# A gated two-expert convolution layer on one core: the router's four one-column products made into one of four columns, and the next-to-last shared products moved ahead of the projections

## The chip, the cores and the metric

The kernel runs on one core of a Trainium2 chip. The metric is the device time of one execution in microseconds (us). The time before is 1753.57 us, the median of 3 runs (1753.20 to 1753.87).

## The reference

For each of 16 images of 256 channels by 64 by 64 pixels, the first 128 channels go through a shared branch, and the last 128 through two of four experts that a router picks:

```python
h = silu(dwconv3(x_s, sw_dw) * s1 + b1)
out_s = silu(conv1x1(h, sw_pw) * s2 + b2)
g = silu(mean(x_d, axis=(2, 3)) @ rw1.T + rb1)         # the router: 128 -> 16 -> 4
topw, topi = top_k(softmax(g @ rw2.T + rb2), 2)
# each chosen expert: 1x1 conv to 256, silu, 3x3 depthwise conv, silu, 1x1 conv to 128, + x_d
out_d = sum_over_experts(gate * expert(x_d))
out = conv1x1(concat(out_s, out_d), pw) * bn_s + bn_b + x
```

All data is float32.

## The kernel before

An image is cut into 4 chunks of 16 rows (1024 pixels), so that there are 64 steps k = 0 to 63 (`STEPS`, `LAST` = 63). Each step does this, spread over the engines:

- TensorE (PE): four `expand` products (two blocks of 128 hidden channels for each of two experts), a tiled depthwise conv of the shared branch (`sconv`, writes `mm` from `x_slot`) and one of the fourth expert block (`conv`, from `h_slot`), `proj` (the sum of four blocks of `h2`, in two halves of 512 pixels, half 1 first), `spw` (the shared 1x1 product, from `h2s`), and `final` for the two halves m = 0, 1 of the output channels (two products from `out_s`, two from `out_d`).
- ScalarE (ACT) evicts most of them through Silu: `expand`, `sconv` and `conv` in four parts each, and `spw` into `out_s` (`shared_out`). It makes the products of taps for GpSimd (`prod`), and `expert` writes `h2`.
- VectorE (DVE) does the taps of two blocks in PSUM (`acc0`, `acc1`), and evicts `proj` (`out_d`, one instruction for each half) and `final` (`x_res` for m = 0, `x_d` for m = 1).
- GpSimd (POOL) adds the tap products of a third block and does the small arithmetic of the router.
- SyncE (SP) issues every DMA. `unshuffle_conv` and `unshuffle_sconv` each issue four DMAs that put the evicted conv back in the order of channels (`h2`, block 3, and `h2s`). The first of `unshuffle_conv(k)` waits until `proj(k-1)` has read `h2`; `unshuffle_sconv(k)` stands behind it in SP's order.

The order of each engine's work is written out: a list for the first steps (`PE_FIRST` and the like), then a list of (item, lag) that is gone through for each k (`PE_ORDER` and the like). `program()` strings them together, and `ENDING` names items of the last step that are left out of it. The products of PE take turns in two PSUM buffers, `mm0` and `mm1`: a group waits until the one two places before it in PE's order is drained (`plan_psum`, `drained`). So an item that changes place changes buffers and waits with it. `proj` begins its half 1 when half of an older conv is evicted (`second_bank`), `spw` waits for all of it.

The router works once an image. ACT sums each of the four chunks into a column of `xsum` (an `accum_out`). The router's products for the image 9 steps ahead are guests in `proj`: they are issued after the second product of half 1, into a column of half 0 of the same PSUM buffer. ACT reads them in `router_hidden` into `hid`, and half 0 of `proj` starts only when `hid` is written. The first two images (k = 3, 7) are handled in `PE_FIRST` ahead of this; the other 14 are guests. At the very end `proj_last` and `final_last` take the place of `proj` and `final` for k = 63, with `acc0` and `acc1` as PSUM buffers of the final products, and the output leaves in halves.

Of the kernel before, what the change touches and what calls it, by code (L numbers as in the profile page):

```python
# [10 lines left out]
ACT = mybir.ActivationFunctionType  # L11
# [4 lines left out]
E, K, R = 4, 2, 16  # L16
CHUNKS = 4
# [5 lines left out]
LAST = STEPS - 1  # L23
# [46 lines left out]
S_RW1 = S_SBN + 2 + 2 * PARTS  # L70
# [13 lines left out]
BELOW = 6  # L84
PRODS = 3

EARLY = 1
LAST_BLOCKS = (1, 3, 2, 0)


N_DVE, N_POOL = 7, 32
# [122 lines left out]
def last_chunk(k):  # L214
    return k % CHUNKS == CHUNKS - 1


def guest(name, k):

    return k >= AHEAD[name]  # L220


def program(first, order):


    yield from first
    done, lags = set(first), [item[-1] for item in order]
    for k in range(-max(lags), STEPS - min(lags)):
        for *name, lag in order:
            c = k + lag  # L230
            if not 0 <= c < STEPS or (*name, c) in done or name[0] in ROUTER and not last_chunk(c):
                continue
            if (*name, c) in ENDING:
                continue
            if (*name, c) == ("proj", LAST):
                yield ("spw", LAST)
            if name[0] not in AHEAD or not guest(name[0], c):
                yield (*name, c)

ENDING = {("spw", LAST), *((name, m, LAST) for name in ("final", "store") for m in range(2))}


def plan_psum():


    order = list(program(PE_FIRST, PE_ORDER))
    return {g: (n % 2, order[n - 2] if n >= 2 else None) for n, g in enumerate(order)}  # L250


def moe_conv_kernel(nc, x, xs, experts, shared, out):
    with ExitStack() as ctx:
        def sb(name, shape, dt=F32):
            return ctx.enter_context(nc.sbuf_tensor(name, [P, *shape], dt))

        def sem(name):
            return ctx.enter_context(nc.semaphore(name))
# [18 lines left out]
        stat = sb("stat", [S_LEN])  # L278
# [3 lines left out]
        warm = sb("warm", [1])  # L282
        xsum = sb("xsum", [CHUNKS])
        hid = sb("hid", [1])
        logit = sb("logit", [E])
        lmax = sb("lmax", [1])
        zed = sb("zed", [E])
# [57 lines left out]
        pe_router = sem("pe_router")  # L345
# [5 lines left out]
        act_sconv = sem("act_sconv")  # L351
        act_outs = sem("act_outs")
        act_sum = sem("act_sum")
        act_hid = sem("act_hid")
        act_zsilu = sem("act_zsilu")
        pool_route = sem("pool_route")
# [27 lines left out]
        def small(name, k):  # L384

            return mm[plan[("proj", k - AHEAD[name]) if guest(name, k) else (name, k)][0]]
# [8 lines left out]
        def natural(t, o):  # L395

            return t.rearrange("p (o q m x) -> p o q m x", o=2, q=2, m=PAIRS)[:, o]
# [9 lines left out]
        def _(sp):  # L407
# [112 lines left out]
            for name, *arg, k in program(SP_FIRST, SP_ORDER):  # L520
                if name == "load_stat":
                    load_stat(*arg)
                elif name == "load_xd":
                    load_xd(k)
                elif name == "load_sum":
                    load_sum(k)
                elif name == "load_res":
                    load_res(k)
                elif name == "load_slots":
                    load_slots(k)  # L530
                elif name == "fill_slots":
                    fill_slots(k)
                elif name == "unshuffle_conv":
                    unshuffle_conv(k)
                elif name == "unshuffle_sconv":
                    unshuffle_sconv(k)
                elif name == "store":
                    store(k, *arg)
                elif name == "fetch":
                    fetch_expert(k, *arg)  # L540
# [12 lines left out]
        def _(pool):  # L553
# [114 lines left out]
            for name, *arg, k in program(POOL_FIRST, POOL_ORDER):  # L668
                if name == "add":
                    add(k, *arg)  # L670
                elif name == "route":
                    route(k, *arg)
# [3 lines left out]
        def _(act):  # L676
# [15 lines left out]
            def router_hidden(k):  # L692
                i_static = k // CHUNKS
                act.wait_ge(pe_router, i_static + 1)
                if i_static >= 1:
                    act.wait_ge(pe_logit, i_static)
                nc.scalar.activation(hid[0:R, :], small("router", k)[0:R, 0:1], ACT.Silu,
                                     bias=stat[0:R, S_RB1:S_RB1 + 1], scale=1.0 / (H * W)).then_inc(act_hid, 1)

            def router_silu(k):  # L700
# [257 lines left out]
        def _(pe):  # L958
            def drained(group, second_bank=False):


                name, *rest = plan[group][1]
                s, value = drain[name](*rest)
                if second_bank and name in ("conv", "sconv"):
                    value -= PARTS // 2
                return s, value
# [82 lines left out]
            def final_last(m, half=None):  # L1049


                ps = acc[m][:].rearrange("p y w -> p (y w)")
                if half is None:
                    pe.wait_ge(act_h2[m], LAST + 1)
                    pe.wait_ge(act_outs, LAST + 1)
                    for n in range(2):
                        nc.tensor.matmul(ps[:, HALF * n:HALF * (n + 1)], pw_s[:, 0, P * m:P * (m + 1)],  # L1057
                                         out_s[:, HALF * n:HALF * (n + 1)], start=True, stop=False)
                else:
                    pe.wait_ge(dve_outd, 2 * LAST + 2 - half)  # L1060
                    cols = slice(HALF * half, HALF * (half + 1))
                    nc.tensor.matmul(ps[:, cols], pw_s[:, 1, P * m:P * (m + 1)], out_d[:, cols],
                                     start=False, stop=True).then_inc(pe_final[m], 1)

            def proj_last():

                k, par = LAST, (LAST // CHUNKS) % 2
                ps = mm[plan[("proj", k)][0]]
                pe.wait_ge(*drained(("proj", k)))
                final_last(EARLY)  # L1070
                for half in (1, 0):
                    cols = slice(HALF * half, HALF * (half + 1))
                    for n, b in enumerate(LAST_BLOCKS):
                        if b != PE_BLOCK:
                            pe.wait_ge(act_h2[b], k + 1)
                            mmul = nc.tensor.matmul(ps[:, cols], proj_w[:, par, b // 2, P * (b % 2):P * (b % 2 + 1)],  # L1076
                                                    h2[:, b, cols], start=(n == 0), stop=(n == BLOCKS - 1))
                            continue
                        pe.wait_ge(h2n_in, 16 * PARTS * (k + 1))
                        for o in range(2):  # L1080
                            src = natural(h2[:, b], o)[:, :, PAIRS // 2 * half:PAIRS // 2 * (half + 1), :]
                            dst = ps[:, cols].rearrange("p (m o x q) -> p o q m x", o=2, q=2, x=CPAIRS)[:, o]
                            nc.tensor.matmul(dst, proj_w[:, par, b // 2, P * (b % 2):P * (b % 2 + 1)], src,
                                             start=False, stop=False)
                    mmul.then_inc(pe_proj, 1)
                    if half == 1:
                        final_last(1 - EARLY)
                for half in (1, 0):
                    for m in range(2):
                        final_last(m, half)  # L1090
# [22 lines left out]
            def router(k):  # L1113
                if not guest("router", k) and plan[("router", k)][1]:
                    pe.wait_ge(*drained(("router", k)))
                pe.wait_ge(act_sum, k + 1)
                for c in range(CHUNKS):
                    mmul = nc.tensor.matmul(small("router", k)[0:R, 0:1], stat[:, S_RW1:S_RW1 + R], xsum[:, c:c + 1],  # L1118
                                            start=(c == 0), stop=(c == CHUNKS - 1))
                mmul.then_inc(pe_router, 1)  # L1120

            def logits(k):

# [31 lines left out]
def build(nc):  # L1155
    x = nc.dram_tensor("x", (B, C, H, W), F32, kind="ExternalInput").ap()
    xs = nc.dram_tensor("xs", (B, CHUNKS, P, TGROUPS, PAIRS, SLOT_W), F32, kind="ExternalInput").ap()
    experts = [nc.dram_tensor(f"experts{s}", (E, P, n), F32, kind="ExternalInput").ap()
               for s, n in enumerate((X_LEN0, X_LEN1))]
    shared = nc.dram_tensor("shared", (P, S_LEN), F32, kind="ExternalInput").ap()  # L1160
    out = nc.dram_tensor("out", (B, C, H, W), F32, kind="ExternalOutput").ap()
    moe_conv_kernel(nc, x, xs, experts, shared, out)
# [103 lines left out]
```

## Time and profile before

| | |
|---|---|
| median of 3 runs | 1753.57 us |
| the profiled execution's own time | 1752.03 us |
| its span in the profile | 1750.2 us |
| PE busy | 1704.2 us, 97% |
| ACT busy | 1574.5 us, 90% |
| DVE busy | 1563.3 us, 89% |
| POOL busy | 1306.3 us, 75% |
| DMA queue q1, share of 16 engines | 76.2% |
| granted PE clock, mean | 0.998 |

The times of the trace count from the span's start. One program matmul on float32 stands in the trace as two passes, and each pass as a weight load (PEld) and a matmul (PE). A group of four passes, such as one 128x1024 product, takes 1.72 us when it follows other matmuls. The ends of matmuls are modelled, so that starts are safer to subtract than ends.

### The profile page before, as it was taken

The page shows a single profiled execution, that of the slowest core. Times are in us where ns is not written, and L with a number is a line of the kernel's source. Part 1 is how long each engine was busy: PE and PEld are TensorE (multiplying, and loading weights), DVE is VectorE, ACT ScalarE, POOL GpSimd, SP SyncE. Part 2 cuts the span into 40 slices and gives each one's busy share as a digit, 9 for nine tenths or more (in the row PEclk, how much of TensorE's full clock was granted, in tenths as well). Part 3 has the DMA queues.
Part 4 walks back from the last instruction along what each step waited for, and adds up shares of the span by engine and source line. Part 5 has one row for each costly group of instructions (what it writes and reads, how often), then busy time and mean ns, then how long its engine had stood idle before and what let it go on. Part 6 is the DMA issues. An engine that isn't in the chain of part 4 may idle for free.

```text
span 1750.2 us, 33579 instructions
## 1 busy us (share of the span) xinstructions
PE 1704.2 (97%) x11688; PEld 795.1 (45%) x11688; DVE 1563.3 (89%) x1462; ACT 1574.5 (90%) x1890; POOL 1306.3 (75%) x1028
## 2 busy tenths in 40 slices
PE   4899999999999999999999999999999999999997
PEld 2344444444444444444444444444444444444443
DVE  4888999999899998989998999998999989999995
ACT  6999999999999999989999999999999999898883
POOL 3778777777778778778787777777787787777773
PEclk9999999999999999999999999999999999999999
DMA  5576769778788778779787797787787787796683
GB/s 215 163 219 201 242 187 256 226 220 247 217 222 251 232 204 245 230 209 266 205 235 236 207 257 229 224 239 223 215 252 224 205 249 232 197 255 189 188 232 109
DMA packets 207097, 387.28 MB, mean 221 GB/s; under 512 B 23120, under 2 KB 154192, under 8 KB 198736
## 3 DMA queue, kind: packets, MB, share of 16 engines
q1 hardware_dynamic: 206928, 385.12, 76.2%
q8 instruction: 94, 1.54, 0.4%
q14 instruction: 75, 0.61, 0.1%
HBM read 181.61 MB, written 67.11 MB: 142 GB/s over the span
## 4 chain that ended last, share of the span: by engine, by line
PE 95%; ACT 2%; DVE 1%; issue 1%; DMA 1%; POOL 0%; SPq 0%; ACTq 0%; DVEq 0%; POOLq 0%
PE mm L1038 25%; PE mm L975 24%; PE mm L1100 24%; PE mm L989 13%; PE mm L1013 6%; DVE acc L877 1%; ACT h L720 1%; DMA x_d<-x 0%; PE mm L1127 0%; PE mm L1076 0%; DMA sel<-experts 0%; PE mm L1118 0%; ACT prod L748 0%; PE acc L1057 0%; ACT h_rows L726 0%
## 5 line engine op out<-in xcount | busy, mean ns | idle before, releaser
L561 POOL TENSOR_TENSOR part_sum<-part_sum,prod 128x1008 f32<-128x1008 f32 (+3 forms) x512 | 1188.0, 2320 | 382.8 <-ACT prod L748 364.7
L877 DVE SCALAR_TENSOR_TENSOR acc<-h,sel,acc 128x1008 f32<-128x1008 f32 (+3 forms) x1024 | 1239.1, 1258 | 16.1 <-ACT acc L758 10.6
L748 ACT ACTIVATE prod<-h,sel 128x1008 f32<-128x1008 f32 (+3 forms) x512 | 575.7, 1125 | 0.0
L975 PE MATMUL mm<-x_d,sel 128*128 128x512 f32 x1024 | 484.5, 598 | 9.8 <-DMA sel<-experts 8.3
L1038 PE MATMUL mm<-h,proj_w 128*128 128x512 f32 x1008 | 456.9, 602 | 0.2 <-ACT h L720 0.2
L975 PEld LDWEIGHTS mm<-x_d,sel 128*128 128x128 f32 x1024 | 195.4, 192 | 257.2 <-issue 220.4
L1038 PEld LDWEIGHTS mm<-h,proj_w 128*128 128x128 f32 x1008 | 184.4, 190 | 223.9 <-issue 202.4
L720 ACT ACTIVATE h<-mm,sel 128x1024 f32<-128x1024 f32 x192 | 230.3, 1200 | 53.8 <-PE mm L975 51.2
L1100 PE MATMUL mm<-out_s,pw_s 128*128 128x512 f32 x504 | 237.3, 593 | 2.9 <-ACT out_s L798 2.8
L1100 PE MATMUL mm<-out_d,pw_s 128*128 128x512 f32 x504 | 236.9, 593 | 0.0
L780 ACT ACTIVATE conv_out<-mm,sel 128x256 f32<-128x256 f32 x256 | 143.0, 560 | 20.8 <-PE mm L989 16.3
L896 DVE SCALAR_TENSOR_TENSOR out_d<-x_d,gate_sum,mm 128x512 f32<-128x512 f32 x126 | 94.1, 747 | 74.9 <-PE mm L1038 74.9
L771 ACT ACTIVATE h<-acc,sel 128x1024 f32<-128x1024 f32 x128 | 153.7, 1201 | 7.4 <-DVE acc L877 4.6
L1100 PEld LDWEIGHTS mm<-out_s,pw_s 128*128 128x128 f32 x504 | 94.6, 189 | 125.0 <-issue 66.8
L1100 PEld LDWEIGHTS mm<-out_d,pw_s 128*128 128x128 f32 x504 | 95.9, 190 | 120.4 <-issue 120.4
L989 PE MATMUL mm<-h_slot,sel 64*32 64x256 f32 x4096 | 130.6, 377 | 10.2 <-issue 4.3
L789 ACT ACTIVATE sconv_out<-mm,stat 128x256 f32<-128x256 f32 x256 | 129.3, 559 | 1.8 <-PE mm L989 1.7
L989 PE MATMUL mm<-x_slot,stat 64*32 64x256 f32 x4096 | 125.3, 379 | 0.2 <-ACT h L720 0.2
L1013 PE MATMUL mm<-h2s,stat 128*128 128x512 f32 x256 | 120.4, 593 | 0.0
L726 ACT ACTIVATE h_rows<-mm,sel 128x512 f32<-128x512 f32 x128 | 93.3, 781 | 25.0 <-PE mm L975 25.0
L909 DVE SCALAR_TENSOR_TENSOR x_res<-mm,fbias,x_res 128x1024 f32<-128x1024 f32 x63 | 80.9, 1284 | 34.5 <-PE mm L1100 34.5
L798 ACT ACTIVATE out_s<-mm,stat 128x1024 f32<-128x1024 f32 x64 | 77.2, 1206 | 35.1 <-PE mm L1013 35.0
(78 smaller groups left out, 890.4 us busy)
## 6 DMA issues: line engine op xcount, KB each, us to landing
x_slot<-xs SPq DMA_DIRECT2D x64, 1056.0 KB, 5.1
h_slot<-h_rows SPq DMA_DIRECT2D x512, 132.0 KB, 10.0
x_d<-x SPq DMA_DIRECT2D x64, 512.0 KB, 7.5
x_res<-x SPq DMA_DIRECT2D x64, 512.0 KB, 8.4
h2s<-sconv_out SPq DMA_DIRECT2D x256, 128.0 KB, 6.7
h<-conv_out SPq DMA_DIRECT2D x256, 128.0 KB, 8.3
out<-x_res SPq DMA_DIRECT2D x63, 512.0 KB, 9.1
out<-x_d SPq DMA_DIRECT2D x63, 512.0 KB, 9.7
```

The lines of the kernel that those rows point to most:

```text
L561: nc.gpsimd.tensor_tensor(total, total, prod[:, (n - 1) % PRODS, rows, x0:x1], ALU.add).then_inc(pool_add, 1)
L720: nc.scalar.activation(h[:, b, ROWS * c:ROWS * (c + 1), :].rearrange("p y w -> p (y w)"), src, ACT.Silu, bias=bias, scale=scale).then_inc( ...
L748: nc.scalar.activation(dst[:, r0 - ROWS * c:r1 - ROWS * c, x0:x1], h[:, POOL_BLOCK, r0 + dy:r1 + dy, x0 + dx:x1 + dx], ACT.Copy, scale=wei ...
L771: nc.scalar.activation(h2[:, b, :], src.rearrange("p y w -> p (y w)"), ACT.Silu, bias=weights(par, b // 2, X_B2 + b % 2), scale=weights(pa ...
L780: nc.scalar.activation(conv_out[:, j, :], mm[plan[("conv", k)][0]][:, QUARTER * j:QUARTER * (j + 1)], ACT.Silu, bias=weights(par, 1, X_TB ...
L789: nc.scalar.activation(sconv_out[:, j, :], mm[plan[("sconv", k)][0]][:, QUARTER * j:QUARTER * (j + 1)], ACT.Silu, bias=stat[:, S_TB + j:S_ ...
L877: nc.vector.scalar_tensor_tensor(dst, src, w, dst, ALU.mult, ALU.add).then_inc(dve_tap[b], 1)
L975: mmul = nc.tensor.matmul(ps[:, HALF * n:HALF * (n + 1)], weights(par, b // 2, X_EXP + P * (b % 2), P), x_d[:, par, ROWS * c + ROWS // 2 * ...
L989: mmul = nc.tensor.matmul(ps[32 * gc:32 * (gc + 1), at:at + QUARTER], w[rows, 32 * (2 * g + d):32 * (2 * g + d + 1)], slots[rows, g, :, d: ...
L1013: mmul = nc.tensor.matmul(columns(ps[:, HALF * o:HALF * (o + 1)]), stat[:, S_SPW:S_SPW + P], natural(h2s[:], o), start=True, stop=True)
L1038: mmul = nc.tensor.matmul(dst, proj_w[:, par, b // 2, P * (b % 2):P * (b % 2 + 1)], src, start=(b == 0), stop=(b == BLOCKS - 1))
L1100: mmul = nc.tensor.matmul(ps[:, HALF * n:HALF * (n + 1)], pw_s[:, half, P * m:P * (m + 1)], src[:, HALF * n:HALF * (n + 1)], start=(half = ...
```

## The change

Three things are edited. (1) The router's four products of one column, added up in PSUM, become one product of four columns; ACT adds the four columns with a Copy that has an `accum_out`, waits for that, and then does the Silu. (2) `spw(62)` stands ahead of `proj(62)` on PE, and `shared_out(62)` ahead of `expert(1, 63)` on ACT. (3) In `proj_last` both `final_last` products from `out_s` stand behind half 1, where one of them stood ahead of it.

```diff
-EARLY = 1
+FIRST_OUT = 1
@@ program()
-            if (*name, c) == ("proj", LAST):
-                yield ("spw", LAST)
+            yield from AHEAD_OF.get((*name, c), ())
@@
-ENDING = {("spw", LAST), *((name, m, LAST) for name in ("final", "store") for m in range(2))}
+AHEAD_OF = {("proj", LAST - 1): [("spw", LAST - 1)], ("proj", LAST): [("spw", LAST)],
+            ("expert", FIRST_OUT, LAST): [("shared_out", LAST - 1)]}
+ENDING = {*sum(AHEAD_OF.values(), []), *((name, m, LAST) for name in ("final", "store") for m in range(2))}
@@ router_hidden(k)
-                nc.scalar.activation(hid[0:R, :], small("router", k)[0:R, 0:1], ACT.Silu,
+                nc.scalar.activation(hid_terms[0:R, :], small("router", k)[0:R, 0:CHUNKS], ACT.Copy,
+                                     accum_out=hid_sum[0:R, :]).then_inc(act_hid_sum, 1)
+                act.wait_ge(act_hid_sum, i_static + 1)
+                nc.scalar.activation(hid[0:R, :], hid_sum[0:R, :], ACT.Silu,
@@ proj_last()
-                final_last(EARLY)
...
                     if half == 1:
-                        final_last(1 - EARLY)
+                        for m in range(2):
+                            final_last(m)
@@ router(k)
-                for c in range(CHUNKS):
-                    mmul = nc.tensor.matmul(small("router", k)[0:R, 0:1], stat[:, S_RW1:S_RW1 + R], xsum[:, c:c + 1],
-                                            start=(c == 0), stop=(c == CHUNKS - 1))
-                mmul.then_inc(pe_router, 1)
+                nc.tensor.matmul(small("router", k)[0:R, 0:CHUNKS], stat[:, S_RW1:S_RW1 + R], xsum[:], start=True, stop=True
+                                 ).then_inc(pe_router, 1)
```

At the end of PE's order, before the change, after the convs of step 63 (`x_slot` into `mm1`, `h_slot` into `mm0`): `proj(62)`, then `spw(62)` (from `h2s`), `final(62)`, `spw(63)`, and `proj_last`.

```order
L989 MATMUL mm0<-h_slot,sel1 32x256 x32
L1038 MATMUL mm1<-h2,proj_w 128x512 x3
L1038 MATMUL mm1<-h2,proj_w 128x2x256
L1038 MATMUL mm1<-h2,proj_w 128x512 x3
L1038 MATMUL mm1<-h2,proj_w 128x2x256
L1013 MATMUL mm0<-h2s,stat 128x2x256 x2
L1100 MATMUL mm1<-out_s,pw_s 128x512 x2
L1100 MATMUL mm1<-out_d,pw_s 128x512 x2
L1100 MATMUL mm0<-out_s,pw_s 128x512 x2
L1100 MATMUL mm0<-out_d,pw_s 128x512 x2
L1013 MATMUL mm1<-h2s,stat 128x2x256 x2
L1057 MATMUL acc1<-out_s,pw_s 128x512 x2
```

The same place of the change (its lines are numbered some seven higher):

```order
L996 MATMUL mm0<-h_slot,sel1 32x256 x32
L1020 MATMUL mm1<-h2s,stat 128x2x256 x2
L1045 MATMUL mm0<-h2,proj_w 128x512 x3
L1045 MATMUL mm0<-h2,proj_w 128x2x256
L1045 MATMUL mm0<-h2,proj_w 128x512 x3
L1045 MATMUL mm0<-h2,proj_w 128x2x256
L1107 MATMUL mm1<-out_s,pw_s 128x512 x2
L1107 MATMUL mm1<-out_d,pw_s 128x512 x2
L1107 MATMUL mm0<-out_s,pw_s 128x512 x2
L1107 MATMUL mm0<-out_d,pw_s 128x512 x2
L1020 MATMUL mm1<-h2s,stat 128x2x256 x2
L1082 MATMUL mm0<-h2,proj_w 128x512
```

`spw(62)` now stands first and writes `mm1`, which the conv from `x_slot` wrote before it; `proj(62)` writes `mm0`. Behind `spw(63)` the half 1 of `proj_last` comes at once.

On ACT the last steps before the change are the end of the evictions of the convs of step 63 with tap products between them, then `expert(1, 63)` (`h2<-acc1`), `shared_out(62)`, the two other `expert` items and `shared_out(63)`.

```order
L780 ACTIVATE conv_out<-mm0,sel1 128x256
L748 ACTIVATE prod<-h,sel1 128x15x63
L771 ACTIVATE h2<-acc1,sel0 128x1024
L798 ACTIVATE out_s<-mm0,stat 128x2x8x64
L771 ACTIVATE h2<-acc0,sel0 128x1024
L771 ACTIVATE h2<-part_sum,sel1 128x1024
L798 ACTIVATE out_s<-mm1,stat 128x2x8x64
```

After the change:

```order
L787 ACTIVATE conv_out<-mm0,sel1 128x256
L755 ACTIVATE prod<-h,sel1 128x15x63
L805 ACTIVATE out_s<-mm1,stat 128x2x8x64
L778 ACTIVATE h2<-acc1,sel0 128x1024
L778 ACTIVATE h2<-acc0,sel0 128x1024
L778 ACTIVATE h2<-part_sum,sel1 128x1024
L805 ACTIVATE out_s<-mm1,stat 128x2x8x64
```

`shared_out(62)` has moved ahead of `expert(1, 63)`, which waits for the whole of `proj(62)`.

## Rows read from the trace of the kernel before

**Rows 1.** The page, the chain that ended last, by engine.

```profile
PE 95%; ACT 2%; DVE 1%; issue 1%; DMA 1%; POOL 0%; SPq 0%; ACTq 0%; DVEq 0%; POOLq 0%
```

**Rows 2.** Windows: stretch, length, busy us (instructions) by engine, PEclk, DMA share, GB/s.

```profile
128.00:1507.00 1379.00, 1376.83 (x9490) 643.61 (x9490) 1262.12 (x1182) 1276.82 (x1535) 1060.35 (x832) 1.00 0.79 228
```

**Rows 3.** Timeline of PE at one router, and all router products (duration min/median/max).

```profile
128.00 0.35 PE L1118 MATMUL mm<-xsum,stat 128*16 128x1 f32 x8
128.28 0.70 PE L1038 MATMUL mm<-h,proj_w 128*128 128x512 f32 x1
...
L1118 PE MATMUL mm<-xsum,stat x128: 163/163/178, 10.6 to 1507.7; 128*16 128x1 f32 x128
```

**Rows 4.** Waits of PE from 130 to 1680 us: total, times, longest.

```profile
PE mm L989 <- issue: 2.4, 5, 1.2
```

**Rows 5.** Timeline of ACT around the last router: start, us, [idle before <-releaser].

```profile
1506.72 1.13 ACT L748 ACTIVATE prod<-h,sel 128x1008 f32<-128x1008 f32 x1
1507.94 0.25 ACT L697 ACTIVATE hid<-mm,stat 16x1 f32<-16x1 f32 x1
...
1515.01 1.20 ACT L720 ACTIVATE h<-mm,sel 128x1024 f32<-128x1024 f32 x1 [0.40 <-PE mm L975]
```

**Rows 6.** Timeline of PE behind the last router.

```profile
1507.83 5.42 PE L1038 MATMUL mm<-h,proj_w 128*128 128x512 f32 x12
```

**Rows 7.** Timeline of ACT in the first microseconds: two sums over x.

```profile
8.97 0.19 ACT L689 ACTIVATION_READ_ACCUMULATOR x_sum<-x_d 128x1 f32 x1
9.28 1.06 ACT L689 ACTIVATE x_sum<-x_d 128x1024 f32<-128x1024 f32 x1
```

**Rows 8.** Windows, columns as above, while the first weights of the experts load.

```profile
17.00:18.00 1.00, 0.00 (x0) 0.00 (x0) 0.16 (x1) 0.00 (x0) 0.59 (x3) 1.00 1.00 410
```

**Rows 9.** Timeline of ACT behind the second image's router.

```profile
36.78 1.46 ACT L726 ACTIVATE h_rows<-mm,sel 128x512 f32<-128x512 f32 x2 [0.26 <-PE mm L975]
```

**Rows 10.** The chain that ended last, in order of time, at the end.

```profile
1710.47 1.96 PE mm L989 x64
1712.43 7.07 PE mm L1038 x16
...
1721.25 1.21 ACT out_s L798
...
1722.60 7.11 PE mm L1100 x16
1729.71 1.73 PE mm L1013 x4
...
1732.81 1.96 PE acc L1057 x4
...
1743.36 3.45 PE acc L1062 x8
```

**Rows 11.** Timeline of ACT at the end.

```profile
1712.99 0.55 ACT L789 ACTIVATE sconv_out<-mm,stat 128x256 f32<-128x256 f32 x1
...
1714.47 0.55 ACT L780 ACTIVATE conv_out<-mm,sel 128x256 f32<-128x256 f32 x1
...
1717.78 1.09 ACT L748 ACTIVATE prod<-h,sel 128x945 f32<-128x945 f32 x1
```

**Rows 12.** Timeline of SP, and issue to landing of h2s for steps 63 and 62.

```profile
1719.60 2.82 SPq L467 DMA_DIRECT2D h<-conv_out  x4
1722.61 2.46 SPq L467 DMA_DIRECT2D h2s<-sconv_out  x4
...
DMA to landing us min/median/max: 2.0/2.0/2.0
...
DMA to landing us min/median/max: 3.1/3.4/3.6
```

**Rows 13.** Timeline of DVE at the end.

```profile
1720.79 3.70 DVE L877 SCALAR_TENSOR_TENSOR acc<-h,sel,acc 128x960 f32<-128x960 f32 x3
1726.32 1.28 DVE L909 SCALAR_TENSOR_TENSOR x_res<-mm,fbias,x_res 128x1024 f32<-128x1024 f32 x1 [1.82 <-PE mm L1100]
```

More of the change, by code:

```diff
@@ L284, in moe_conv_kernel @@
         hid = sb("hid", [1])
+        hid_terms = sb("hid_terms", [CHUNKS])
+        hid_sum = sb("hid_sum", [1])
         logit = sb("logit", [E])
@@ L353, in moe_conv_kernel @@
         act_sum = sem("act_sum")
+        act_hid_sum = sem("act_hid_sum")
         act_hid = sem("act_hid")
```

## Prediction

> **What bounds the kernel now.** I read the chain of work that ended last first: 95% of it is PE [rows 1]. Then the busy time of the long middle stretch, from 128 to 1507 us: PE works 1376.83 of 1379.00 us at the full granted clock, while ACT (1276.82), DVE (1262.12) and POOL (1060.35) each leave over 100 us idle [rows 2]. So in the middle a microsecond taken from PE is a microsecond of the span, and one put on ACT is free as long as it fits in one of ACT's gaps. What little PE waits there (2.4 us in 5 places, ended by nothing that the profile shows) stands inside the tiled convs [rows 4]. Last I followed the chain through the end, where PE does stop: twice it waits for ACT to evict a shared product, once behind `spw(62)` and once behind `spw(63)` [rows 10]. The change touches both the middle (the router) and this end.
>
> **The router on PE.** Before, eight passes stand in a row. They start at 128.00 us and the next product at 128.28; the row lasts 0.35 us with the last pass's 0.163 in it, so the passes follow each other every (0.35 - 0.163) / 7 = 0.027 us, and what is left, 0.28 - 7 x 0.027 = 0.09, is the way from the last pass to the next weights [rows 3]. The change leaves two passes. Six are gone: 6 x 0.025 to 0.027, say 0.15 us. Four columns instead of one is nothing: a pass of 512 columns takes 0.43 us (1.72 us for four), so three more columns are 0.003 us. 128 rows of such passes in the trace are 16 routers; 14 of them are guests in `proj` in the PE-bound stretch, so 14 x 0.15 = 2.1 us. The bounds: below, 14 x 6 x 0.02 = 1.7 us, if the first passes of a group are what costs; above, everything between the two starts, 14 x 0.28 = 3.9 us, which would need two passes that cost nothing. I take 2.1, since the spacing is a plain division of one row.
>
> The Trainium skill, TensorE: Matmul & The Clock Gate, section Wait — 56ns, not 53.3ns?, gives two floors for small matmuls: about 25 ns start to start, and about 62 ns for each MATMUL when the sequencer's microcode decodes them. By the second this term would be 14 x 6 x 0.062 = 5.2 us (an estimate from that page), and the trace speaks against it: its spacing is 0.027 us.
>
> **The router on ACT.** The trace has no Copy with accumulation on 16x4. Its nearest row is the sum over x: the read of the accumulator starts at 8.97 us and the next instruction, which waits for it, at 9.28, so read and self-wait are 0.31 us [rows 7]. In front stands a small activation like `hid`'s own, 0.25 us [rows 5], of which a follower sees 0.15 (the sums of rows 7 hand over 0.1 us before they end). So `hid` starts 0.15 + 0.31 = 0.46 us later behind the same start. Two things could suffer. First, half 0 of `proj` waits for `hid`. After the change the copy can start when the previous `prod` lets go and PE's pass has ended, near 1507.8 us, `hid` starts near 1508.25 and ends near 1508.5. Half 0 comes four passes of 0.43 us plus the exposed load (0.1) behind 1507.83, and its weights are wanted one pass earlier, so at 1509.2, or 1509.05 after the change [rows 5, 6]. The cover is 0.5 us; without it PE would wait 14 times. Second, what is queued behind on ACT: `conv_out` parts and `prod`, all 0.46 us later. The next `expand` eviction had waited 0.40 us for PE at 1515.01, which swallows nearly all of it [rows 5]. I cost the middle at nothing on ACT.
>
> **The start.** The first router is on a pure chain of latencies: 0.46 later on ACT, 0.16 sooner on PE, 0.30 us in all. But it leads to the DMA of the experts' weights, and the DMA engines are full at that time (share 1.00, 410 GB/s in the microsecond in which that DMA is issued) [rows 8]: with loads queued ahead, it lands when the bytes are through. I take 0 and keep 0.30. The second image's `hid` stands in ACT's queue while the pipeline fills, where nothing on PE need hide it; the next gap, 0.26 us at 36.78 [rows 9], leaves 0.46 - 0.26 = 0.2 us. Start: +0.2, bounds 0 and 0.76.
>
> **The end.** All times here are those of the chain. Before, the wait behind `spw(62)` is 1722.60 - (1712.43 + 7.07 + 1.73) = 1.37 us and brings 0.24 of exposed load with it (7.11 instead of 4 x 1.72 = 6.88); the one behind `spw(63)` is 1732.81 - 1731.44 = 1.37 with 0.24 likewise [rows 10]. Together 3.2 us that can go. After the change:
> - `spw(62)` waits for all four parts of the shared conv; the last is evicted at 1712.99 + 0.55 = 1713.54 [rows 11], and PE needs 0.14 us to follow (from 1721.25 + 1.21 to 1722.60) [rows 10]. It starts at 1713.68 instead of running on at 1712.43: a new wait of 1.25 us. It ends at 1715.64. `proj(62)` needs two parts of `conv_out`, ready at 1715.02 [rows 11], and ends at 1715.64 + 6.88 = 1722.52, where before it ended at 1719.50.
> - `shared_out(62)` runs at 1718.8 behind the last `prod` [rows 11] and is done at 1720.0, so `final(62)` follows at once and ends at 1729.40. DVE's `out_d` comes behind half 0 at 1722.5, then three taps of 3.6 us in all, `x_res` from 1726.8 to 1728.1 [rows 13]: in time.
> - What is late next is `h2s` of step 63. SP starts `unshuffle_conv(63)` when `proj(62)` is read, 0.10 us behind it, and the four `h2s` DMAs are issued by 1722.61 + 2.46 = 1725.07, the last one from about 1724.5, 4.9 us behind SP's start at 1719.60; it lands after 2.0 [rows 12]. Before, this was 1726.5, with `spw(63)` at 1729.71 and 3 us in hand. Now it is 1722.52 + 0.10 + 4.9 + 2.0 = 1729.5, plus 0.14: `spw(63)` starts at about 1729.7, a new wait of 0.3 us and 0.24 of load.
> - Behind it no wait is left: 1731.7 + 4 x 3.44 = 1745.4 against 1743.36 + 3.45 = 1746.8 before. `out_s` is evicted under half 1.
>
> End: -1.4 us. Its bounds hang on the landing. For step 62, with other transfers about, the same DMAs took 3.4 us [rows 12], which would make it 0.0; if they land at once, it is -1.9.
>
> **Sum.** -2.1 + 0.2 - 1.4 = -3.3 us. The profiled execution would go from 1752.03 to 1748.7; the runs' median lies 1.5 above that execution, so 1753.57 - 3.3 = 1750.3 us. A change of 0.2% (3.5 us) is about what a measurement of this kernel tells from none, so the forecast lies just short of that.
>
> **Rivals.**
> (a) Both parts arrive as sized, within 1 us: 0.62.
> (b) A wait takes the place of the removed one: `h2s` lands as late as in step 62, or the start shows its 0.76 us, or both. Speaks for it: 0.3 us of wait is in my own sum already. Against: the DMA queue is nearly empty there. -2.1 + 0.2 + 0 = -1.9, with the start's bound -1.3: 1751.7 to 1752.3. Chance 0.17.
> (c) A pass costs more of the path than its spacing: by 0.35 / 8 = 0.044 us a pass [rows 3] the term is 3.7 us, by its bound 3.9, and the sum is -5.1, 1748.5. The waits in the convs [rows 4] may also shrink or grow by about 1 us, since the stream of passes ahead of them gets shorter and nothing shows what ends them. Chance 0.16. The second floor of the Trainium skill's page lies beyond this: its 5.2 us (an estimate) would give 1747.2, and I give it no chance of its own, since 0.044 is the most that the row allows.
> (d) Slower: `hid` comes too late for half 0 at each of the 14 guests. It decides once copy, read, wait and Silu take over 0.5 us more than the 0.7 that I count, and costs 14 us for each further microsecond: to end 3.5 us slower the four must take (3.5 + 3.3) / 14 = 0.49 us beyond that cover, 1.7 us in all, 1757. No row speaks for it: read and wait are 0.31 in rows 7. Chance 0.05, half of it over 0.2% slower.
>
> The range holds (a), the near part of (b) and (c): 1748.5 to 1752.3. Faster by over 0.2% means under 1750.06: somewhat under half of (a), and (c): 0.27 + 0.15 = 0.42. Slower 0.03, the rest 0.55.
>
> **What would show it.** In the changed profile a guest router should be two passes with the next product 0.13 us behind its start; `hid` should start about 0.45 us behind the copy's start, and PE should show no wait ended by `hid`. At the end PE should wait about 1.2 us for `sconv_out` ahead of `spw(62)`, not at all ahead of `final(62)`, a few tenths ahead of `spw(63)`, and not ahead of `final_last`. I am wrong if ACT's 0.46 us shows up on PE in the middle, if the `h2s` DMAs land later, or if the waits inside the convs move by more than a microsecond.

## The result: the change made the kernel slower

| | before | change |
|---|---|---|
| median of 9 runs | 1753.87 us (1751.16 to 1756.09) | 1759.66 us (1757.67 to 1764.40) |
| ratio to before, 95% interval | | 1.0037 [1.0025, 1.0049] |
| the profiled execution's own time | 1752.03 us | 1761.56 us |
| its span | 1750.2 us | 1759.8 us |

The forecast was 1750.3 us, so it missed by 9.4 us and on the wrong side. The two things that were costed came out as costed. First the router on PE, in the timeline of the changed kernel, to be held against [rows 3]:

```profile
133.18 0.20 PE L1124 MATMUL mm<-xsum,stat 128*16 128x4 f32 x2
133.31 1.98 PE L1045 MATMUL mm<-h,proj_w 128*128 128x512 f32 x4
```

The next product starts 0.13 us behind the router's, where it was 0.28: 0.15 us for each of the 14 guests. On ACT, the last guest router (compare [rows 5]):

```profile
1518.22 1.13 ACT L755 ACTIVATE prod<-h,sel 128x1008 f32<-128x1008 f32 x1
1519.29 0.16 ACT L701 ACTIVATE hid_terms<-mm 16x4 f32<-16x4 f32 x1
1519.36 0.18 ACT L701 ACTIVATION_READ_ACCUMULATOR hid_terms<-mm 16x1 f32 x1
1519.58 0.29 ACT L704 ACTIVATE hid<-hid_sum,stat 16x1 f32<-16x1 f32 x1
```

`hid` starts 0.29 us behind the copy (0.46 was reckoned), and PE has no wait for it in the middle. The chain that ended last, at the end (compare [rows 10]):

```profile
1721.54 2.03 PE mm L996 x64
...
1724.06 0.56 ACT sconv_out L796
1724.62 0.04 issue
1724.67 1.98 PE mm L1020 x4
1726.65 6.88 PE mm L1045 x16
...
1738.56 2.02 DMA h2s<-sconv_out
1740.58 0.14 issue
1740.71 1.95 PE mm L1020 x4
1742.67 0.86 PE mm L1082 x2
...
1752.98 3.45 PE acc L1069 x8
```

From the last conv's start to the end of the last product it is 1756.43 - 1721.54 = 34.89 us, against 1746.81 - 1710.47 = 36.34 before: -1.45 us, where -1.4 was forecast.

The loss is elsewhere. PE's waits from 130 to 1690 us, where [rows 4] have 2.4 us in 5 places:

```profile
PE mm L996 <- issue: 9.3, 9, 2.5
```

The longest stands in the middle of a conv. The timeline of PE there:

```profile
1138.44 1.96 PE L996 MATMUL mm<-x_slot,stat 64*32 64x256 f32 x64
1140.19 1.46 PE L996 MATMUL mm<-h_slot,sel 64*32 64x256 f32 x34
1144.09 1.09 PE L996 MATMUL mm<-h_slot,sel 64*32 64x256 f32 x30 [2.45 <-issue]
```

All 64 passes have the same operands, weights and PSUM buffer, and nothing is waited for between the 34th and the 35th. (Before, the same conv ran from 1132.61 to 1134.48 without a stop.) There is also a loss near 126 us, in the fill of the pipeline:

```profile
126.51 3.67 PE L996 MATMUL mm<-h_slot,sel 64*32 64x256 f32 x64 [3.77 <-issue]
130.11 3.14 PE L1045 MATMUL mm<-h,proj_w 128*128 128x512 f32 x4
```

and the windows over it (columns as in [rows 2]):

```profile
124.00:128.00 4.00, 1.49 (x32) 1.00 (x40) 3.96 (x5) 0.48 (x2) 1.68 (x2) 0.71 1.02 380
128.00:132.00 4.00, 4.00 (x50) 1.63 (x31) 1.96 (x2) 1.73 (x3) 0.00 (x0) 0.50 0.18 72
```

Before, PE waited 1.89 us there, the conv took 1.96 and the four passes 1.99. After the wait of 3.77 us the granted clock is 0.50, the 1.2 GHz level, and the same work takes 1.71 and 1.15 us longer. The balance of the two profiles: +6.9 (waits in the convs), +1.9 and +2.9 (at 126 us), +0.4 (start), -2.1, -1.45, in all +8.6 of the 9.6 us between the spans. The rest is waits under 0.3 us, which the view leaves out.

### The profile page after: what moved, and what is told of

It is laid out like the page before. It is cut to its first block, busy times and chain, and to the rows that moved or that the text cites. A ratio compares the mean times of both kernels' runs of the same rounds, so it can differ in the third digit from the quotient of the medians.

```text
span 1759.8 us, 33420 instructions
## 1 busy us (share of the span) xinstructions
PE 1706.3 (97%) x11592; PEld 793.4 (45%) x11592; DVE 1563.1 (89%) x1462; ACT 1579.0 (90%) x1922; POOL 1307.3 (74%) x1028
## 4 chain that ended last, share of the span: by engine, by line
PE 94%; ACT 2%; issue 2%; DVE 1%; DMA 1%; SPq 0%; POOL 0%; ACTq 0%; DVEq 0%; POOLq 0%
PE mm L1045 25%; PE mm L982 24%; PE mm L1107 24%; PE mm L996 13%; PE mm L1020 6%; DVE acc L884 1%; ACT h L727 1%; DMA x_d<-x 0%; ACT prod L755 0%; PE mm L1132 0%; PE mm L1082 0%; ACT h_rows L733 0%; DMA sel<-experts 0%; ACT sconv_out L796 0%; SPq L471 0%
## 5 line engine op out<-in xcount | busy, mean ns | idle before, releaser
L996 PEld LDWEIGHTS mm<-h_slot,sel 64*32 64x32 f32 x4096 | 86.0, 107 | 54.8 <-issue 29.4
```

Of the source, the lines that this page charges most:

```text
L996: mmul = nc.tensor.matmul(ps[32 * gc:32 * (gc + 1), at:at + QUARTER], w[rows, 32 * (2 * g + d):32 * (2 * g + d + 1)], slots[rows, g, :, d: ...
```

## Theories, and the first four kernels

Three theories stood. **S**, the stream: the change takes 12 instructions out of each of 16 routers, 192 of PE's 24114 (a program matmul on float32 is four: two weight loads, two passes; all counts here are of PE's records in the traces), and PE stops where its next instructions have not come. **A**, ScalarE: its longer chain in the router costs time. **D**: one late landing (`h_slot`, 126 us) and what follows.

**e1_router_alone** has only the router's part of the diff.

> Only the router part of the change; the order of the end is that of before. Theory S (instruction stream): the change takes 192 instructions out of PE's stream (12 an image), so that the places where one 16 KB block of instructions ends and the next must be there move against the tiled convs, where PE uses up 128 instructions in 1.8 us; stalls inside the convs grow from about 2.4 to 9 us. Then this kernel is slower than the changed one by the 1.4 us that the end gives: about 1761 us, with the convs' waits (ended by nothing shown) near 9 us from 130 to 1690 us. Rival A (ScalarE): the added Copy and self-wait make the tiled convs' inputs late; then the same 1761, but the waits would be ended by ACT or a DMA. Rival D (a landing): the 4.8 us lost near 122 us (a late DMA into h_slot and a clock dip behind it) is chance of single executions; then it comes and goes between runs whatever the kernel.

Measured: 1764.68 us, 1.0055 [1.0041, 1.0068], 3.7 us more than S had said; the view of waits has 10.7 us of `<- issue` in 10 places, none ended by ACT or a DMA. **e2_order_alone** has only the new order.

> Only the order of the end (spw(62), shared_out(62), final_last); the router is that of before. PE's stream has the same number of instructions as before. S: 1.4 us faster than before, 1752.4 us, conv waits as before (2.4 us). A: the same. D: the same, with the landing at 122 us on either side.

Measured: 1753.31 us, 0.9995 [0.9986, 1.0004]. The loss belongs to the router. The waits of its profiled execution (4.0 us in 10 places, the longest 0.7) are 1.6 us above those of before, so some of this changes without the router. **e3_refilled** is the whole change, with 12 instructions that do nothing put back into each router:

```diff
@@ router(k), behind the product (guests: 4 each behind the first three blocks of half 0)
+                    for _ in range(FILL):
+                        pe.sem_inc(pe_filler, 1)      # nobody waits for pe_filler
```

> The whole change, and 12 increments of an otherwise unused semaphore on PE at each router (behind the first three products of half 0 of proj, where 0.86 us of matmul covers four of them), so that PE's stream is as long as before at every conv. S: conv waits go back to about 2.4 us and the time to 1753.9 - 2.1 - 1.4 = 1750.4 us, up to 1752 if the increments cost some of their 0.05 us. A: stays at about 1759.7, since ScalarE's work is that of the change. D: between, with the landing at 122 us deciding.

Measured: 1753.85 us, 0.9991 [0.9982, 1.0000]. ACT's chain is still there, and the loss is gone. But S had said 1750.4 to 1752 and waits near 2.4 us, and missed both: the profiled execution, the longest of its eleven, has 6.2 us in 8 places. So this kernel speaks against A, and not for the size that S gave. **e4_before_96** is the kernel before with 96 such increments at the very start of PE's stream.

> The kernel before, with 96 increments of an unused semaphore at the start of PE's stream, where PE waits some 8 us for the first sums anyway. All work, order and waits are those of before; only the blocks of 256 instructions end 96 instructions earlier in the program. S: the conv waits change (to anything from 0 to 20 us) and the time with them, by over 2 us either way. A and D: the time of before, 1753.9 us, within 1 us.

Measured: 1767.01 us, 1.0079 [1.0066, 1.0093]. The increments delay the first router by 5.0 us (15.60 against 10.58 us), 3.4 of which remain at 60 us, and the other 11.4 us of the 14.8 between the spans come later: waits in convs, at 131.38, 190.51 and 1147.25 us among them, and stretches below the full clock behind two. So the same work in the same order costs 0.8% more once it is shifted in the stream. S stands, A falls.

## What PE waits for

The page's third part has one line on instructions (packets, MB, share of the DMA engines). Before the change:

```profile
q8 instruction: 94, 1.54, 0.4%
```

After it:

```profile
q8 instruction: 93, 1.52, 0.4%
```

(e3_refilled has 94 again.) 1.54 MB in 94 packets are 16 KB each, and 24114 records / 94 are about 256 each: PE's instructions come in blocks of 256 by DMA. I numbered PE's records in each trace by their starts, from 0. **Every** stop of over 0.3 us inside a conv between 135 and 1690 us, in all fourteen traces of this document, falls at a number of the form 256 n + 193. One remainder in all of them is what the edge of a block would give; why it is 193 the traces don't show. The wait at 1144.09 above is number 15553 = 60 x 256 + 193.

The view of waits shows these stops too small. It counts from the modelled end of the last pass, 0.38 us behind its start, while passes in a conv start every 0.03 us. From record to record the stops of over 0.3 us in the convs (135 to 1690 us) add up to 6.8 us in 12 places before the change and to 13.8 in 12 places after it. The difference, 7.0 us, is the 6.9 of the view.

The view of the DMA queues of the changed kernel, from 1126.4 us (PE began the block before at 1126.76) to 1141.7:

```profile
q1 hardware_dynamic: 2571, 3.11, 86.5%
```

And from 1141.7 to 1144.1:

```profile
q1 hardware_dynamic: 89, 0.74, 81.5%
q8 instruction: 1, 0.02, 2.4%
```

No block is fetched for 15.3 us, while 3.11 MB of data go through the same engines. The fetch starts at 1141.77, PE has run out at 1141.27, and goes on at 1144.09, 2.32 us behind the fetch's start. Data in the way is not the whole of it, though. Part of that stretch, from 1135.1 to 1136.7 us:

```profile
DMA packets 0, 0.00 MB, mean 0 GB/s; under 512 B 0, under 2 KB 0, under 8 KB 0
```

PE had begun the block before 8 us earlier, the DMA engines were empty, and the fetch didn't start.

Two numbers then decide over each edge: how long PE takes over the 256 instructions before it, and how late the fetch starts. In products of 512 columns 256 instructions last over 50 us. In the two tiled convs, which are 256 passes and loads in 3.6 us, they don't: the blocks that end inside a conv last 3.6 to 25 us in the changed kernel's trace. Where the edges lie in the convs follows from the instruction count: four steps have 1506 instructions with a router in them before the change, 1494 after, so each removed instruction shifts all later edges by one.

The Trainium skill, Runtime: NRT & Kernel Launch, section Instruction fetch mechanics, gives the same blocks (16 KiB, 256 instructions, fetched by the engine's own DMA queue while it executes the page before), and says that the cost of crossing a block's boundary is mostly hidden. The block size agrees with the traces here; "hidden" does not: 9.3 us of waits stand at such edges.

## Kernels that set where the edges lie

Four kernels put filler where PE waits anyway. The scaffold (e5; `PAD[k]` increments are given out, up to four behind each product of `expand`, between the shared convs of steps k-1 and k):

```diff
+PAD = {1: 16, 2: 14, 3: 16, **{k: (8, 8, 13, 13)[k % 4] for k in range(4, 62)}}
@@ expand(k, b), in the loop over the two halves
+                    fill()
@@ the PE loop, behind shared_conv(k)
+                    due[0] = PAD.get(k + 1, 0)
```

With it each step has 384 instructions, so two steps are three blocks, and "an edge at p" means that in every other step a block ends p instructions behind the first of the shared conv (and p + 128 or p - 128 in the others).

> The whole change, with PE's stream of instructions brought into step with its blocks of 256: semaphore increments that nobody waits for (8, 8, 13 and 13 in four steps, 46 ahead of the fourth), spread behind the expanding products, make every step 384 instructions, so that in the convs of every step a block ends 14 or 142 instructions behind the first product of the shared conv, and never in the stretch from 150 on in which all stalls of the five traces so far lie. Theory S (PE waits inside the convs for its next block of instructions, and the change moved the places): the waits inside the tiled convs fall from 9.3 us after the change and 2.4 us before it to under 1.5 us, and what the fillers cost is hidden behind PE's waits of those stages; 1746 us (1743 to 1750). Theory A (ScalarE's longer chain in the router costs time) says no gain over the change: 1757 to 1762 us. Theory D (the late landing of h_slot at 126 us alone) says 1755 to 1757 us, if that landing comes back to 124 us, as the waits in the convs are then no matter of position.

> The same as the kernel with the blocks in step, with 50 more increments ahead of the fourth step, so that a block ends 220 instructions behind the first product of the shared conv in every other step (30 of them) and 92 behind it in the others. Theory S: a wait in conv(k) in nearly each of those 30 steps, each 0.3 to 2.5 us, 10 to 40 us in all: 1765 us (1757 to 1785). Theories A and D: no difference to the kernel with 14 and 142, within 1 us, since the work and the number of instructions are the same but for 50.

> The whole change, with the 192 instructions that it removes from PE put back as 24 increments ahead of the second step and 12 ahead of every fourth, spread behind the expanding products, where PE waits anyway (the third run put them into the router itself). From the second step on, each shared conv starts at the instruction number that it has in the kernel before. Theory S: waits in the convs as before the change (2.4 us by the profile, 2 to 4), and the change shows what was predicted for it: before less 2.1 and 1.4, 1751.1 us (1749 to 1753). Theory A: as the change, 1757 to 1762. Theory D: 1755 to 1757.

**e8_act_part** has the new order and ACT's part, while PE keeps four products:

```diff
-                nc.tensor.matmul(small("router", k)[0:R, 0:CHUNKS], stat[:, S_RW1:S_RW1 + R], xsum[:], start=True, stop=True
-                                 ).then_inc(pe_router, 1)
+                for c in range(CHUNKS):
+                    mmul = nc.tensor.matmul(small("router", k)[0:R, c:c + 1], stat[:, S_RW1:S_RW1 + R], xsum[:, c:c + 1],
+                                            start=True, stop=True)
+                mmul.then_inc(pe_router, 1)
```

> The order of the change and ScalarE's part of the router (sum of four columns, the read of the accumulator, the wait and the second activation), while PE keeps four products of one column, into four columns, so that its stream is as long as before. Theory S: 1753.3 us as the order alone gave (1752 to 1755): ScalarE's 0.27 us more is hidden. Theory A: 14 routers by up to 0.3 us, and what they trigger, so 1757 to 1764. Theory D: between them, if the fourth column or the later start moves the landing of h_slot.

| kernel | PE's records | median us | ratio, 95% | waits in the convs <-issue (total, times, longest) |
|---|---|---|---|---|
| before | 24114 | 1753.17 | 1 | 2.4, 5, 1.2 |
| change | 23923 | 1759.66 | 1.0037 [1.0025, 1.0049] | 9.3, 9, 2.5 |
| e5, edges at 14/142 | 24573 | 1741.53 | 0.9922 [0.9907, 0.9937] | none |
| e6, edges at 220/92 | 24623 | 1765.36 | 1.0056 [1.0039, 1.0073] | 12.7, 10, 1.9 |
| e7, refilled under cover | 24127 | 1750.61 | 0.9983 [0.9972, 0.9994] | 4.6, 5, 2.3 |
| e8, ACT's part | 24115 | 1751.41 | 0.9988 [0.9979, 0.9997] | 2.1, 4, 0.8 |

(The before of the first row is that of these four; the change's ratio is to its own.) e5 came out 1.5 us below its range, the others within theirs or within 0.6 us of it. In e6 the time came as written, but not the places: the expectation had a wait in nearly each of 30 steps, the view has 10, and from record to record there are 15 stops of over 0.3 us, 18.5 us in all (e5 has none). e5 and e6 differ by 50 instructions that do nothing, ahead of the fourth step, and by 23.8 us. e7 puts the edges back to where they are before the change and comes out at 1750.61 us; the forecast for the change was 1750.3. e8 shows ACT's part hidden. PE's waits in e5, from 135 to 1690 us:

```profile
PE mm L1118 <- ACT out_s L807: 1.4, 1, 1.4
PE mm L1007 <- DVE x_d L918: 0.9, 1, 0.9
```

The same view of e6:

```profile
PE mm L1007 <- issue: 12.7, 10, 1.9
```

One of the ten in e6's timeline, 45 passes into the second conv (2 x (64 + 45) = 218 instructions in, the weight loads counted):

```profile
1029.55 1.96 PE L1007 MATMUL mm<-x_slot,stat 64*32 64x256 f32 x64
1031.31 1.49 PE L1007 MATMUL mm<-h_slot,sel 64*32 64x256 f32 x45
1034.39 1.05 PE L1007 MATMUL mm<-h_slot,sel 64*32 64x256 f32 x19 [1.60 <-issue]
```

## What makes the fetch late, and what the change is worth without it

**e9_before_in_step**: the kernel before, with the scaffold.

> The kernel before, with the same kind of fillers (0, 4, 13 and 13 in four steps, 22 ahead of the fourth), so that its blocks of instructions end 14, 138 or 142 behind the first product of the shared conv. It tells what the change is worth when neither kernel waits for instructions in its convs. Theory S: the change in step took 1741.5 us; its two gains, 2.1 us from the routers and 1.4 us at the end, are missing here: 1745 us (1743.5 to 1747), and under 1.5 us of waits in the convs. If the gain of the kernel in step came from something in the change itself, this one stays near 1753 us.

Measured: 1744.48 us, 0.9942 [0.9928, 0.9955], and no wait in the convs:

```profile
PE mm L1000 <- DVE x_d L911: 0.9, 1, 0.9
```

The change in step (e5) has 0.9922, so with the edges out of the way it is worth 0.0020, 3.5 us; 3.3 were forecast. (The two were compared with different runs of before, and their intervals overlap; the gain rests on the medians, 2.95 us apart, and on the runs themselves, 1739.55 to 1742.26 and 1743.71 to 1744.79, which don't overlap. e12 below, another version of the change without stops, was compared with the same runs of before as e9: 0.9914 against 0.9942, 4.6 us.)

**e10_small_sel** is e6 with small loads of the experts' weights (16 columns of them, after the first two images):

```diff
+                n = None if i_static < 2 else 16
-                sp.dma_start((sel0, sel1)[s][:, par, :],
-                             experts[s][bass.ds(e, 1), :, :].rearrange("a p l -> (a p) l")).then_inc(sel_in[par][s], 16)
+                sp.dma_start((sel0, sel1)[s][:, par, 0:n],
+                             experts[s][bass.ds(e, 1), :, 0:n].rearrange("a p l -> (a p) l")).then_inc(sel_in[par][s], 16)
```

> The kernel with a block's end at 220, but the experts' weights are loaded whole only for the first two images; after that 16 columns of them are (so the output is computed with old weights). In the kernel with whole loads the waits in the convs of 1.3 to 2.1 us come in eight places, about 1.3 us after SyncE issued those loads (sel, 0.93 MB). Theory S with the fetch standing behind the data in the DMA queues: those eight waits fall to 0.5 us or less, 9 to 13 us in all, 1754 us (1750 to 1757). If the fetch is late for another reason than the data (a fixed delay after it is asked for, or SyncE's own issues), the waits stay and the time is 1763 to 1766 us.

Measured: 1753.58 us, 0.9998 [0.9988, 1.0007], 11.8 us less than e6. The waits in its convs:

```profile
PE mm L1008 <- issue: 2.0, 7, 0.5
```

None over 0.5 us is left; the longest were 1.9. The data of `sel` is what made the long ones of those waits long. It isn't what made the fetches late at all: in six of those eight places the fetch starts 8.6 to 8.8 us behind the start of the block before in e10, and 9.8 to 10.6 in e6 (from the records).

**e11_small_stores** is e6 with stores of 2 of each 16 rows.

```diff
-                dst = out[k // CHUNKS, P * m:P * (m + 1), ROWS * c:ROWS * (c + 1), :]
+                dst = out[k // CHUNKS, P * m:P * (m + 1), ROWS * c:ROWS * c + 2, :]
```

> The kernel with a block's end at 220, but each store of the output but the last writes 2 of its 16 rows or so (the rest of the output is left unwritten): 0.9 MB less of the 6.6 MB that a step moves. It takes data away at the start of the busy stretch, some 20 us ahead of the conv. Theory S with the fetch behind the data: the queues drain about 2 us earlier and the waits in the convs shrink, the eight long ones least, since the sel loads are issued late: 5 us of 17 or more, 1758 us (1750 to 1762). If only what is issued just ahead of the fetch counts: 1763 to 1766 us, no change.

Measured: 1763.07 us, 1.0046 [1.0031, 1.0062]: 2.3 us less than e6 with overlapping intervals, and the view of waits has 11.1 us in 12 places against 12.7 in 10. My version of the theory, by which any byte taken from the busy stretch brings the fetch forward, missed: the stores are issued some 20 us ahead of the conv, and taking them away did little. (A step moves 6.1 MB by the profile's page, 387.28 MB in 64 steps, not the 6.6 of the expectation.)

**e12_at_180** is e6 with 40 more increments at the beginning (`PAD = {1: 60, 2: 26, 3: 50, ...}`).

> As the kernel with a block's end at 220, with 40 more increments in the first steps, so that the end lies 180 instructions behind the first product of the shared conv (and 52 in the other steps). In the convs 256 instructions take 3.6 us, so PE asks for the block 0.56 us earlier. Theory S with a fetch that starts when the queues drain, whatever PE does: each wait is 0.56 us longer, in 15 to 30 places: 8 to 17 us more, 1775 us (1771 to 1785). If the fetch starts a fixed time after PE enters a block, nothing changes: 1764 to 1768 us.

Measured: 1739.85 us, 0.9914 [0.9899, 0.9929]. This missed by 35 us, and both answers that I had written down were wrong. Its waits over the 1555 us:

```profile
PE mm L1118 <- ACT out_s L807: 1.4, 1, 1.4
PE mm L1007 <- DVE x_d L918: 0.9, 1, 0.9
```

The traces tell why. The DMA queues of e12, for the same block as the one at 1034.39 in e6, from 1003.9 (PE began the block before at 1003.81) to 1014.1:

```profile
q1 hardware_dynamic: 1972, 2.86, 108.8%
```

And from 1014.1 to 1014.6:

```profile
q1 hardware_dynamic: 183, 0.17, 104.4%
q8 instruction: 1, 0.02, 14.0%
```

The fetch starts at 1014.27, with the data engines full before and after, 10.5 us behind the start of the block before. So it doesn't wait until they are empty. In e6 the block before began at 1021.74, the fetch started at 1032.06, 10.3 us later, and in the 10.3 us 2.19 MB of data went by. The DMA queues of e6 from 1021.6 to 1032.0:

```profile
q1 hardware_dynamic: 1682, 2.19, 80.4%
```

In this pair the delay is the same; what differs is how soon PE is through with the block. At 180 the block before begins 76 instructions ahead of the convs, long products most of them, and lasts 17.8 us (1003.81 to 1021.57); at 220 it begins 36 ahead of them and lasts 10.7 us (1021.74 to 1032.42). Delay and 2.3 us for the fetch itself are 12.8 and 12.7 us: in time in the one, 2.0 us late in the other, which is the gap of 1.97 us between the two passes' starts at 1032.42 and 1034.39. Over all fourteen profiles, from 100 us on, the rule "PE stops for over 0.25 us when the fetch's start + 2.35 us comes over 0.25 us behind the start of its last instruction" names 128 of the 138 stops of over 0.25 us in convs, with 4 false alarms among 714 edges in convs without such a stop (counted from the records, not a view of the profile).

That rule starts from when the fetch starts, and what sets that is only in part shown. It is tempting to say that the fetch is asked for when PE enters the block before and takes its turn behind the data queued by then. The traces speak against it. In e6 PE began a block at 1076.23 us, and its next one was fetched at 1084.88; from 1080.8 to 1084.8:

```profile
DMA packets 0, 0.00 MB, mean 0 GB/s; under 512 B 0, under 2 KB 0, under 8 KB 0
```

Of the 136 stops between 135 and 1690 us, 128 have such a hole of over 0.5 us, with no packet on any DMA engine, between the start of the block before and the start of the fetch. 181 fetches came over 1 us behind the block's start and directly behind such a hole; 172 of them started within 3.1 us of PE's first pass of a shared conv, 106 of them at 0.7 to 1.0 us (0.87 in the case above, where that conv starts at 1084.01). So a fetch that had not started while data was in flight mostly did not start on empty engines either, before PE was in the tiled conv, and data in flight by then, as that of `sel` (e10), made it later still. Why the first is so stays open: no kernel here isolated it.

## Why the prediction was wrong, point by point

- **The router on PE**, -2.1 us: right. 0.13 us behind the start, as written. The whole sum of -3.3 us comes back, within what these runs can tell, in e7 (1 - 0.9983, 3.0 us) and in e5 against e9 (3.5 us).
- **The router on ACT**, 0: right. It took 0.29 us where 0.46 was reckoned, and e8 costs nothing.
- **The end**, -1.4 us: right, -1.45. PE waits 1.2 us for `sconv_out`, not at all ahead of `final(62)`, 0.3 for `h2s`, which landed after 2.02 us. e2 alone measured 0.9995 [0.9986, 1.0004], too small to tell from none by itself.
- **The start**, +0.2: the weights' DMA did swallow the first router's delay. But 4.8 us were lost at 126 us, where the conv from `h_slot` started 2.3 us later and the clock fell behind it. In e1 and e4 a half-clock stretch stands there too, in the ten other kernels none. What the change has to do with it was not settled: two blocks of instructions were fetched there, between 110 and 127 us, before only one, and one of SyncE's issues of `h_slot` took 1.35 us (1.40 in e1), where the longest before was 0.78. In e4 neither is so, and the slow stretch stands behind a stop of 2.4 us at a block's edge. No kernel isolated it.
- **The step that failed** is the sentence in rival (c): "The waits in the convs [rows 4] may also shrink or grow by about 1 us, since the stream of passes ahead of them gets shorter and nothing shows what ends them." It had the right cause and no price for it. The view showed 2.4 us of `<- issue` in the midst of identical passes, and I took the size that those waits had as the size of what could change. They grew by 6.9 us, which the prediction itself had named as a sign of being wrong (waits inside the convs that move by more than a microsecond). The bound should have come from the number of places, not from the present total: with some 60 edges in convs and stops of up to 2.5 us, the phase of the edges is worth -10 us (e9, the kernel before without them; 6.8 us of this are its stops from record to record, where the view had 2.4) to +15 (e6, 12 us above before with the change's own 3.5 in it). None of the four rivals held this, since (d), the one on the slow side, was about ACT.

## What to carry to other kernels

Where a tiled stretch runs hundreds of short instructions in a few microseconds, look at `<- issue` in the midst of identical instructions, number the engine's records, and see whether the stops share a remainder modulo 256, and add up the stops from start to start, not from the view; then the instruction count ahead of it is a quantity to be set, and any edit that changes the count on a bound engine is to be compared with its phase held (fillers under a wait), or the phase is what gets measured. Here the phase moved the time by 25 us, seven times what the edit was worth. The version to keep is the change with every step padded to 384 instructions (e12: 0.9914 [0.9899, 0.9929], e5: 0.9922 [0.9907, 0.9937]).

## What was not expected of the hardware

- A block of 256 PE instructions is one packet of 16 KB on the DMA engines that carry the data, and its fetch started 15.0 us behind the start of the block before it in the case shown (up to 18 us in the records), although its share of the engines is 0.4%, and although they were empty for part of that time.
- From the fetch's start to PE's next instruction it was 2.3 us (2.32 and 2.33 in the two cases above; 2.2 to 2.9 at the stops in the records).
- Semaphore increments on PE are not free where PE has nothing else to do: 96 at the start moved the first router from 10.58 to 15.60 us, 0.05 us each. Behind products of 512 columns no cost shows: e5 has 650 of them, and its view of PE's waits has no `issue`.
- An accumulating copy of 16x4, its read and the wait for it put 0.29 us ahead of the next activation.
